# First recurrence of a small MetaFormer kernel: from residues mod 8 to residues mod 4, with its input seeded into PSUM by VectorE

## The diff under test

The first recurrence gets blocks of 4 tokens instead of 8: 64 blocks, so a step has 512 columns, in two chains of 256, and there are 12 steps instead of 17. The comparison is between step 7 and step 11. The identity products are gone: VectorE writes the normalised input of a step straight from the banks that hold Wx into the PSUM bank of that step, two steps ahead, and the product with V is added onto it (`start=False`). VectorE's two seeds of step s + 2 stand behind the sigmoids of step s, ahead of the copy and the additions to the residual stream, which now have 512 columns each. The layer before writes its sum to `xR` in another column order, the additions write to `xQ` (`x4`), and the next layer reads it there. The second recurrence keeps its 17 steps of two products; its signals for the normalised input now count halves of a step. The branch that walks token by token is kept in both.

```diff
+RES0 = NQ
+PASS0 = T // RES0
+STEPS0 = 3 * RES0
+CHAINS0 = [(0, H // 2), (H // 2, H)]
+EARLY0 = RES0 + 1
...
+        def place0(c, s):
+            return bank[:, 4 + 2 * c + s % 2, T * (s % RES0 // 2):T * (s % RES0 // 2) + T]
...
+        def state_sum(r, hs=(0, H)):
+
+            return (grid4(x4[:, r], hs), of_residue(xRf, r)[:, slice(*hs)], grid4(y4[:, r, 1:PASS0 + 1, :], hs))
...
+            def rnn0(k):
+                moments(0, k)
+                keep_busy(BUSY_BN[2], 7)
+                pe.wait_ge(S("y_guess"), 1)
+                for s_ in range(STEPS0):
+                    r = s_ % RES0
+                    for c in range(2):
+                        n0, n1 = blocks0(c)
+                        if s_ > 0:
+                            pe.wait_ge(S("step_y0"), 2 * (s_ - 1) + c + 1)
+                        pe.wait_ge(S("seeded"), 2 * s_ + c + 1)
+                        last_y = y4[:, RES0 - 1, n0:n1, :] if r == 0 else y4[:, r - 1, 1 + n0:1 + n1, :]
+                        mm(place0(c, s_), rvt[0], last_y, start=False, stop=True, skip_group_check=True)\
+                            .then_inc(S("step_ps0"), 1)
+
+                pe.wait_ge(S("x_early"), RES0)
+                centre_four(pe, k + 1, 0, x4, range(NQ))
+                pe.wait_ge(S("settled_rows"), 1)
+                full(bank[0:1, 3, 0:1], moved[:, 1:2], ones[:, 0:1]).then_inc(S("settled_sum"), 1)
+                centre_four(pe, k + 1, 1, x4, range(0, 2))
+                ln_spread(pe, ln_at(k + 1))
...
+            def rnn0(k):
+                deviation(0)
+                for s_ in range(STEPS0):
+                    if s_ == STEPS0 - 1:
+                        act.wait_ge(S("y_saved"), 1)
+                    for c in range(2):
+                        n0, n1 = blocks0(c)
+                        act.wait_ge(S("step_ps0"), 2 * s_ + c + 1)
+                        act.activation(y4[:, s_ % RES0, 1 + n0:1 + n1, :], place0(c, s_).rearrange("p (n g) -> p n g", g=G),
+                                       ACT.Sigmoid).then_inc(S("step_y0"), 1)
...
-                xc = grid_cols(xQf, k)
+                xc = grid_cols(xQf, k).rearrange("p (g h) j -> p j h g", g=G)
...
-                dve.tensor_tensor(xc, xc, flat(upd, k).rearrange("p (j n) -> p n j", j=4), ALU.add)\
+                dve.tensor_tensor(flat(xRf, k).rearrange("p (j h g) -> p j h g", j=4, g=G), xc,
+                                  flat(upd, k).rearrange("p (j g h) -> p j h g", j=4, g=G), ALU.add)\
                     .then_inc(S("x_tri"), 1)
...
+                def seed(c, s_):
+                    hs = slice(*CHAINS0[c])
+                    dve.tensor_scalar(place0(c, s_).rearrange("p (h k g) -> p h k g", k=CH, g=G),
+                                      bank[:, 0:CH, :].rearrange("p k (r h g) -> p r h k g", r=RES0, g=G)[:, s_ % RES0, hs],
+                                      rst[:, 7:8], rst[:, 9:10], ALU.mult, ALU.subtract).then_inc(S("seeded"), 1)
+
+                seed(0, 0)
+                seed(1, 0)
+                seed(0, 1)
+                dve.wait_ge(S("step_ps0"), 1)
+                seed(1, 1)
+                dve.tensor_scalar(rst[:, 10:11], rst[:, 9:10], -1.0, None, ALU.mult)
+
+                for s_ in range(STEPS0 - 1):
+                    for c in range(2):
+                        dve.wait_ge(S("step_y0"), 2 * s_ + c + 1)
+                        if s_ + 2 < STEPS0:
+                            seed(c, s_ + 2)
+                    if s_ == 2 * RES0 - 1:
+                        dve.tensor_copy(y4_old[:, :, :], y4[:, s_ % RES0, 1:PASS0 + 1, :]).then_inc(S("y_saved"), 1)
+                    elif s_ >= 2 * RES0:
+                        dve.tensor_tensor(*state_sum(s_ % RES0), ALU.add).then_inc(S("x_early"), 1)
+
+                def change(n0, n1):
+                    dve.tensor_tensor(y4_old[:, n0:n1, :], y4[:, RES0 - 1, 1 + n0:1 + n1, :], y4_old[:, n0:n1, :], ALU.subtract)\
+                        .then_inc(S("y_saved"), 1)
+
+                done = 2 * (STEPS0 - 1)
+                dve.wait_ge(S("y_saved"), 1)
+                dve.wait_ge(S("step_y0"), done + 1)
+                dve.tensor_tensor(*state_sum(RES0 - 1, CHAINS0[0]), ALU.add).then_inc(S("x_early"), 1)
+                change(*blocks0(0))
+                dve.wait_ge(S("step_y0"), done + 2)
+                change(*blocks0(1))
+                dve.wait_ge(S("y_saved"), 3)
+                link(dve.tensor_reduce(out=moved[:, 0:1], in_=y4_old.rearrange("p n g -> p (n g)"), axis=AX, op=ALU.max,
+                                       apply_absolute_value=True))
+                dve.tensor_scalar(moved[:, 1:2], moved[:, 0:1], -1.0 if force_steps else SETTLED, None,
+                                  ALU.is_le).then_inc(S("settled_rows"), 1)
+                dve.tensor_tensor(*state_sum(RES0 - 1, CHAINS0[1]), ALU.add).then_inc(S("x_early"), 1)
...
```

More of the change, by code:

```diff
@@ L614, in _, with add_states @@
             pool.sem_inc(S("b_zero"), 1)
[L617 to L620, removed]
+            def add_states():
+                pool.wait_ge(S("x_early"), EARLY0)
+                pool.wait_ge(S("verdict"), 1)
+                by_steps = pool.value_load(unsettled[0:1, 0:1], min_val=0, max_val=1)
                 with pool.If(by_steps != 0):
[L622 to L625, removed]
+                    pool.wait_ge(S("y_step0"), T + 1)
+                    for r in range(RES0):
+                        pool.tensor_tensor(*state_sum(r), ALU.add).then_inc(S("x_again0"), 1)
+                        pool.wait_ge(S("x_again0"), r + 1)
             pool.wait_ge(S("x_tri"), CH)
[L629 to L636, removed]
+            link(pool.memset(y4[:, RES0 - 1, 1:PASS0 + 1, :], 0.5))
+            link(pool.memset(y4[:, RES0 - 1, 0:1, :], 0.0))
+            pool.sem_inc(S("y_guess"), 1)
+            add_states()
             def experts():
@@ L653, in _ @@
             pool.wait_ge(S("x_moe"), 2 * CH)
-            guess(1)
+            for h in range(2):
+                link(pool.memset(y_[:, h, RES - 1, 1:PASS + 1, :], 0.5))
+                link(pool.memset(y_[:, h, RES - 1, 0:1, :], 0.0))
+            pool.sem_inc(S("y_guess"), 1)
             pool.wait_ge(S("x_back"), 2 * CH - 1)
@@ L1028, in rnn, with first_centre @@
                 full(bank[:, 5, 0:1], quarter, rst[:, 2:3]).then_inc(S("bn_var"), 1)
[L1029 to L1033, removed]
+            def first_centre(k):
+                centre_four(pe, k, 0, x4, range(NQ), signal=False)
+                centre_four(pe, k, 1, x4, range(0, 2))
+            def rnn0(k):
[18 more added lines that the diff above has]
+                ln_spread(pe, ln_at(k + 1))
+                pe.wait_ge(S("verdict"), 1)
+                by_steps = pe.value_load(unsettled[0:1, 0:1], min_val=0, max_val=1)
+                with pe.If(by_steps != 0):
+                    for r in range(RES0):
+                        last = full(bank[:, 4 + r, :], rwt[0], of_residue(xn[:, :], r))
+                    last.then_inc(S("v_step0"), 1)
+                    with pe.Fori(0, PASS0) as n4:
+                        for r in range(RES0):
+                            pe.wait_ge(S("y_step0"), n4 * RES0 + (r + 1))
+                            mm(bank[:, 2 + r % 2, 0:G], ident, z4[:, r, bass.ds(n4, 1), :], start=True, stop=False)
+                            y_at = y4[:, RES0 - 1, bass.ds(n4, 1), :] if r == 0 else y4[:, r - 1, bass.ds(n4 + 1, 1), :]
+                            mm(bank[:, 2 + r % 2, 0:G], rvt[0], y_at, start=False, stop=True).then_inc(S("v_step0"), 1)
+                    pe.wait_ge(S("x_again0"), RES0)
+                    first_centre(k + 1)
+                    full(bank[0:1, 3, 0:1], moved[:, 1:2], ones[:, 0:1]).then_inc(S("v_step0"), 1)
+                    pe.wait_ge(S("y_step0"), T + 2)
+                    full(bank[:, var_bank(ln_at(k + 1)), :], mean32, sq[:, ln_at(k + 1) % 2, :]).then_inc(S("v_step0"), 1)
@@ L1035, in place, with rnn1 @@
+            def rnn1(k):
+                moments(1, k)
+                last_rows(back_bank(1), ident, onto=False).then_inc(S("back_ps"), 1)
+                keep_busy(BUSY_BN[0], 6)
                 def place(s, h):
@@ L1039, in drive @@
                     mm(place(s, h), ident, z_[:, h, s % RES, :, :], start=True, stop=False)
[L1041 to L1045, removed]
+                pe.wait_ge(S("bn_rstd"), 2)
+                pe.wait_ge(S("y_guess"), 2)
                 for s_ in range(STEPS):
@@ L1076, in rnn @@
[L1076 to L1092, removed]
+                            mm(bank[:, 6 + r % 2, 0:G], rvt[1], y_at, start=False, stop=True).then_inc(S("v_step1"), 1)
@@ new lines, in rnn1 @@
+                    pe.wait_ge(S("y_step1"), T + 1)
+                    for r in range(RES):
+                        if r >= 1:
+                            pe.wait_ge(S("rows_again"), r)
+                        for g in range(G):
+                            to = bank[0:PASS, 4 + g // HALF, (g % HALF) * P:(g % HALF + 1) * P]
```

(89 more changed lines are left out.)

121 lines of the change are left out of this document (56 added, 65 removed).

## The computation

```python
    Wx = jnp.einsum('bti,hi->bth', x, W)
    flat = Wx.reshape(B * T, H)
    mean = jnp.mean(flat, axis=0)
    var = jnp.var(flat, axis=0)
    Wx = ((flat - mean) * jax.lax.rsqrt(var + BN_EPS) * gamma + beta).reshape(B, T, H)
    Vt = V.T
    def step(yt, wx_t):
        yt = jax.nn.sigmoid(wx_t + yt @ Vt)
        return (yt, yt)
    y0 = jnp.zeros((B, H), dtype=Wx.dtype)
    _, ys = jax.lax.scan(step, y0, jnp.swapaxes(Wx, 0, 1))
    return jnp.swapaxes(ys, 0, 1)
...
    t = t + _L1_ffn_ref(_ln_t(t), L1_ffn_W, L1_ffn_V, L1_ffn_gamma, L1_ffn_beta)
    x = _from_tokens(t, x)
    x = x + _L2_conv_ref(_ln_c(x), L2_conv_W)
```

## Baseline

| what | value |
|---|---|
| time, median of 3 | 355.37 us (354.14 to 356.04) |
| the profiled execution | 356.39 us, its span 354.6 us |
| PE busy | 321.2 us (91%) |
| DVE busy | 213.9 us (60%) |
| ACT busy | 191.2 us (54%) |
| POOL busy | 72.9 us (21%) |
| chain that ended last | PE 68%, DVE 12%, ACT 9% |
| first recurrence: first sigmoid starts, last starts | 217.1 us, about 231.8 us |
| in 218 to 232 us: PE, ACT, DVE busy | 13.73, 8.78, 7.17 us of 14.00 |

### One profiled run, no edit

The page is one execution under the profiler, slowest core; times in us unless marked ns, Lnnn a source line. Parts: engine busy times, 40 slices in busy tenths (PEclk is TensorE's granted clock), DMA queues, the critical chain, the costliest instruction groups (busy, mean ns, idle before and its releaser), DMA issues.

```text
span 354.6 us, 9939 instructions
## 1 busy us (share of the span) xinstructions
PE 321.2 (91%) x4254; PEld 220.6 (62%) x4254; DVE 213.9 (60%) x458; ACT 191.2 (54%) x417; POOL 72.9 (21%) x79
## 2 busy tenths in 40 slices
PE   6978999999999899989887999979999989998990
PEld 2445665656655788956655537957756757763980
DVE  5689957879974732134876766343437353444993
ACT  2898779898868530014395355654345425323650
POOL 4027688877660000100000000000003000000100
PEclk9999999999999999969999999999999999999996
DMA  7970000000007000003000000000000000000004
GB/s 219 151 213 4 2 2 2 4 4 2 5 22 157 2 4 4 4 3 62 2 0 2 2 0 3 0 5 2 2 0 2 0 2 2 3 2 1 2 0 121
DMA packets 7572, 8.99 MB, mean 25 GB/s; under 512 B 3856, under 2 KB 6816, under 8 KB 7200
## 3 DMA queue, kind: packets, MB, share of 16 engines
q1 hardware_dynamic: 5862, 7.28, 9.5%
q10 hardware_dynamic: 1664, 1.05, 1.0%
HBM read 5.70 MB, written 1.05 MB: 19 GB/s over the span
## 4 chain that ended last, share of the span: by engine, by line
PE 68%; DVE 12%; ACT 9%; issue 4%; DMA 4%; SPq 2%; DVEq 0%; ACTq 0%
PE bank L666 28%; PE bank L1125 6%; PE bank L286 6%; PE bank L1039 4%; PE bank L1050 4%; PE bank L280 4%; DMA arena<-in_w_spec 4%; PE bank L867 2%; PE bank L891 2%; PE bank L303 2%; SPq L530 2%; PE bank L1016 1%; PE bank L780 1%; PE bank L768 1%; PE bank L965 1%
## 5 line engine op out<-in xcount | busy, mean ns | idle before, releaser
L343 ACT ACTIVATE sq<-bank 128x512 f32<-128x512 f32 x33 | 19.5, 591 | 41.1 <-PE bank L280 30.4
L349 ACT ACTIVATE lnv<-bank 128x512 f32<-128x512 f32 x33 | 19.7, 596 | 39.3 <-PE bank L286 39.2
L666 PE MATMUL bank<-xn,sb_w_attn 128*128 128x512 f32 x64 | 34.5, 621 | 3.2 <-DVE attn_scratch L1625 1.8
L286 PE MATMUL bank<-sq,sb_consts 128*128 128x512 f32 x66 | 34.2, 608 | 0.4 <-ACT sq L343 0.4
L590 POOL COPY arena<-arena 64x512 f32<-64x512 f32 (+1 forms) x32 | 33.0, 1105 | 5.4 <-ACT arena L1313 4.6
L1125 PEld LDWEIGHTS bank<-arena,sb_w_late 128*128 128x128 f32 x180 | 23.5, 191 | 10.2 <-DVE arena L1923 6.7
L666 PE MATMUL bank<-arena 64*32 64x256 f32 (+4 forms) x450 | 25.6, 389 | 2.2 <-ACT arena L1313 1.3
L582 POOL TENSOR_TENSOR attn_scratch<-attn_scratch 128x512 f32<-128x512 f32 x16 | 20.4, 1272 | 33.2 <-DVE attn_scratch L1635 33.2
L1050 PE MATMUL bank<-arena,sb_w_late 128*128 128x128 f32 x136 | 26.4, 277 | 0.0
L1039 PE MATMUL bank<-arena,sb_consts 128*128 128x128 f32 x136 | 26.1, 276 | 0.0
L1125 PE MATMUL bank<-arena,sb_w_late 128*128 128x128 f32 (+1 forms) x180 | 25.8, 280 | 0.2 <-DVE arena L334 0.2
(11 more groups left out here) (220 smaller groups left out, 633.7 us busy)
## 6 DMA issues: line engine op xcount, KB each, us to landing
sb_w_late<-in_w_late SPq DMA_DIRECT2D x1, 1100.5 KB, 17.4
arena<-in_w_spec SPq DMA_DIRECT2D x4, 256.0 KB
arena<-arena SPq DMA_DIRECT2D x4, 256.0 KB, 4.2
arena<-fourier SPq DMA_DIRECT2D x1, 768.0 KB, 15.3
sb_w_attn<-in_w_attn SPq DMA_DIRECT2D x1, 641.0 KB, 7.6
xR<-in_x ACTq DMA_DIRECT2D x4, 128.0 KB, 3.2
xR<-in_x SPq DMA_DIRECT2D x4, 128.0 KB, 3.9
arena<-arena SPq DMA_DIRECT2D x4, 128.0 KB, 2.5
```

Of the source, the lines that this page charges most:

```text
L286: pe.matmul(bank[:, var_bank(i), :], mean32, sq[:, i % 2, :], start=True, stop=True)\
L343: act.activation(sq[:, i % 2, :], bank[:, centre_bank(i), :], ACT.Square).then_inc(S("ln_squared"), 1)
L349: act.activation(lnv[:, i % 2, :], bank[:, var_bank(i), :], ACT.Ln, bias=LN_EPS[norm_of(i)])\
L666: return mm(ps, lhsT, rhs, start=True, stop=True)
```

## A guess before measuring

One chain's latency, not TensorE, was to bound the first recurrence at 1.06 us a step, VectorE taking part back. Gains of 1.9 us there and about 0.25 in the second recurrence sum to 2.2: 353.2 us, range 351.0 to 355.4.

## On the chip

Slower: a run takes 110.1% more time than it did.

The changed kernel takes 747.31 us, median of 4 runs (745.64 to 747.54), against 355.71 us for the kernel before in 4 runs. The ratio is 2.101, 95% interval 2.093 to 2.109. The profiled execution took 747.54 us; its span is 745.7 us. Executions over 1.5% above the fastest of the same kernel are left out of every ratio here, but not of the medians, so that the two can differ by some tenths of a per cent.

The account below looks back on a forecast made before the run.

Parts of the forecast that it names:

- the right danger: First recurrence's comparison, after 8 and 12 contractions instead of 9 and 17: one element above 2^-20 means 256 single tokens; slower, 0.12.
- The price of the branch: Walking 256 tokens one by one after a failed comparison: at least half a microsecond each, kernel about 490 us or more.
- a round: First recurrence, one chain: product 0.50 us, sigmoid 0.38, handoffs 0.18, so 1.06 us a step; twelve end near 229.2 us.
- a sum of 512 columns: VectorE's additions behind the steps: about 0.7 us with contiguous operands; 1.1 us at the strided rate, losing nearly all but 0.5 us.
- the flag of the comparison: End of the first recurrence: flag near 231.9 us instead of 233.75, moving the next layer norm by the same 1.9 us.
- VectorE's work behind the last sigmoid: First recurrence's end: delayed last seeds (some 0.3 us), three and a half sums, two differences and a wider reduction take back gain.
- A seed: VectorE's write of a chain's normalised input: 0.45 us (0.32 at 128 columns), two filling 0.9 of each 1.06 us.
- finer signals: Second recurrence: finer signals give about 0.25 us.
- The forecast gain: Whole kernel: 1.9 us from the first recurrence and about 0.25 us from the second, summed to 2.2 us.

## Review

### Why the prediction was wrong

**The main cause.** The changed kernel is slower by 391.6 us because its comparison of two rounds finds the states of the first recurrence unsettled and a branch walks all 256 tokens one after the other. With the limit of that comparison raised to 2^-9 the branch was skipped and the kernel took 352.92 us, ratio 0.9945 (0.9898 to 0.9992) to the kernel before. Everything else in the change was worth 0.55%, about 1.9 us, in that kernel.

**Why the branch is entered: two faults, each enough by itself.** Every block of tokens starts from a guessed state, and each step from there is a contraction: it shrinks what is left of the error of the guess. The comparison asks whether enough steps lie behind it.

1. *One contraction too few.* The comparison now looks at the state after 8 steps from the guess; before, it was 9. With nothing changed but 16 steps for 17 in the old recurrence, the old kernel entered its branch too and took 636.94 us.
2. *Four more contractions lost in one of the two chains.* VectorE writes the normalised inputs of the first chain, its seeds, into PSUM banks 4 and 5, and TensorE is to add its products to them. Just ahead of that, TensorE writes the mean and the variance of the normalisation with `start=True` into one column of these two banks. The account that fits all runs is that the seeds were therefore overwritten on their first use instead of being added to. With the limit at 2^-10 the branch was still entered (747.11 us), at 2^-9 it wasn't: the largest change left is 1,024 to 2,048 times the limit of 2^-20. That fits 4 contractions in place of 8 ahead of the comparison: together with the old kernel, where 8 leave more than 2^-20 and 9 at most that, it means a shrinking by 4.0 to 6.7 times a contraction, if all shrink alike. A loss of three or five would fit this bracket too; four comes from the code, where a chain uses each of the four halves of its two banks for the first time in steps 0 to 3.

With a thirteenth step alone the kernel took 749.81 us; with the mean and the variance written by products as wide as the bank, alone, 747.22 us; with both 356.21 us and no branch. With the thirteenth step and, instead of the width, a delay at least as long as the wide products caused, it took 752.85 us. So the fault follows the columns written, and not the timing. It also agrees with what the Trainium skill states in "PSUM — Partial Sum Buffer", section "PSUM: the matmul accumulator", on the written-bits, which a group's first product clears for the whole bank. What the runs don't show is the bits themselves, or the lost seeds value by value; the link between the one-column products and the overwritten seeds is inferred from these runs.

**The forecast of the outcome.** The prediction was 353.2 us, with a chance of 0.12 for slower. It named the right danger, that states which haven't settled send the kernel through the tokens one by one, and then treated it as the unlikely side. The step that failed is this term: the sum that gave 353.2 us holds the branch at nothing, on no evidence that 8 contractions are enough where 9 had been. They were not, in the old layout either (636.94 us), and the term measured 391.6 us. The text already said that one contraction had been dropped, and nothing in the profile before said how far the old comparison was from its limit. A profile shows that a branch was skipped, not by how much. Nor did the prediction look at what `start=False` would add to, though the diff moved the first write of a PSUM region from TensorE to another engine.

**The price of the branch.** It was put at "at least half a microsecond" a token and about 490 us or more in all. Measured are 1.47 us a token: each of the two products of 8 columns takes 0.57 to 0.59 us at a granted clock of 0.50, the sigmoid 0.18 us; both products wait for the last sigmoid, and the sigmoid for both products. Between the first and the last of the 256 sigmoids lie 374 us (242.9 to 616.9); 10.9 us from the verdict to the first, and 11.7 us from the last to the next layer norm, add to it. The price of a token was too small by a factor of nearly three, and the prediction gave no working for it. The old kernel with 16 steps tells the parts. Its first tokens ran at a granted clock of 1.00 and came 0.83 to 0.85 us apart, so half a microsecond was too little even there. Once its clock was at 0.50, a token took 1.05 us. The rest, 0.42 us, goes with the order of the products: the old branch has the identity product ahead of the wait for the last state, the new one has it behind.

```profile
236.47 0.18 ACT L1475 ACTIVATE arena<-bank 128x8 f32 x1 [0.68 <-PE bank L1076]
237.32 0.18 ACT L1475 ACTIVATE arena<-bank 128x8 f32 x1 [0.68 <-PE bank L1076]
238.15 0.18 ACT L1475 ACTIVATE arena<-bank 128x8 f32 x1 [0.65 <-PE bank L1076]
```

**A step of the new recurrence.** The prediction put a round at 1.06 us and named a chain's latency, not TensorE's work, as the limit. That holds. With the limit at 2^-9 the timeline reads, for ScalarE, two sigmoids and the gap before them:

```profile
219.63 0.81 ACT L1500 ACTIVATE arena<-bank 128x256 f32<-128x256 f32 x2 [0.36 <-PE bank L1064]
220.80 0.82 ACT L1500 ACTIVATE arena<-bank 128x256 f32<-128x256 f32 x2 [0.36 <-PE bank L1064]
221.97 0.82 ACT L1500 ACTIVATE arena<-bank 128x256 f32<-128x256 f32 x2 [0.36 <-PE bank L1064]
```

A round is 1.17 us, 0.11 more than forecast; 12 of them are 14.0 us where the 17 old ones were 15.2. TensorE's weight loads for a round, here from the changed kernel, wait for a sigmoid each time, so TensorE isn't the limit (its matmul records read 12.55 of 13.00 us busy between 215 and 228 us, but their ends are modelled; the weight loads read 6.54):

```profile
217.86 0.73 PEld L1064 LDWEIGHTS bank<-arena,sb_w_late 128*128 128x128 f32 x4 [0.44 <-ACT arena L1500]
```

**VectorE behind the steps.** The prediction expected a sum of 512 columns at about 0.7 us, provided that its operands were contiguous, and the flag of the comparison near 231.9 us. The sum took 0.69 us, and the flag was written by 231.73 us (from 231.58), against 233.75 before. That the flag came out so close is partly luck, for two errors cancel. From the first product to the end of the last sigmoid the steps were to take 13.1 us (12 rounds of 1.06 us and 0.4 us that has no term of its own) and took 14.3 (old: 15.9), mainly since a round was 1.17 us and not 1.06. VectorE's work behind the last sigmoid was to take 2.7 us up to the flag and took 1.8 (old: 1.7). A seed took about 0.50 us and not 0.45. VectorE does take part in setting the pace toward the end, as forecast: in the kernel with the limit at 2^-9, the chain that ended last leaves TensorE at 223.1 us and runs through seeds, the copy and the sums.

```profile
223.56 1.00 DVE bank L1921 x2
224.56 0.33 DVE arena L1938
224.89 0.91 DVE bank L1921 x2
225.80 0.59 DVE xQ L1940
```

**The second recurrence.** It was credited with 0.25 us for its finer signals, and gave nothing: from the first normalised input to the verdict it takes 19.96 us before (328.46 to 348.42) and 19.99 us after (719.22 to 739.21). VectorE works there without a pause, first on the inputs and then on transposes, so starting a product sooner can't end the stage sooner.

**The sum without the branch.** The forecast gain, with no branch taken, was 2.2 us; skipping the branch gave a ratio of 0.9945 (0.9898 to 0.9992), which is 1.9 us with 1.7 to either side. But that kernel is not a valid form of the change: its comparison lets pass a chain that lost a round, and it was loosened to do so. It also needed an edit to ScalarE's counting: four counts that only the branch makes are waited for behind it, so by its code the changed kernel could not have finished without the branch. With both faults mended and the limit as it was, the kernel is slower than before by 0.5% (ratio 1.0054, 1.0009 to 1.0099): the thirteenth round costs 1.17 us, and the two wide products hold up VectorE by 0.74 and 0.75 us more than the narrow ones (1.29 for 0.55, 1.66 for 0.91), together 2.7 us against a gain of 1.9. Measured, the two kernels are 3.3 us apart by their medians (356.21 and 352.92) and 3.9 by their ratios; the intervals of the ratios, some 1.6 us to either side, leave room for the rest.

### What to carry to other kernels

When a change drops iterations in front of a data-dependent branch, ask first for the margin of the test, since the branch's price may dwarf all the rows that one can add up; the iterations counted here were one too few, for 391.6 us against a gain of 2. When another engine writes into PSUM what TensorE is then to add to, list the last `start=True` write of each bank and make sure that it covered every column used. And look for counters that only one side of a branch advances: a branch that is always entered hides a fault on the other side.

### What the runs showed of the hardware that was not expected

The granted clock stayed at 0.50 in both forms of the branch, although TensorE's recorded busy time was very different: 136.08 of 200 us in the changed kernel and 255.01 of 260 us in the old kernel with 16 steps.

```profile
238.00:438.00 200.00, 136.08 (x536) 124.06 (x536) 0.00 (x0) 27.15 (x138) 0.00 (x0) 0.50 0.00 0
```

```profile
238.00:240.00 2.00, 1.46 (x11) 1.19 (x10) 0.00 (x0) 0.53 (x3) 0.00 (x0) 1.00 0.00 0
240.00:241.00 1.00, 0.88 (x4) 0.85 (x4) 0.00 (x0) 0.18 (x1) 0.00 (x0) 0.61 0.00 0
241.00:242.00 1.00, 0.98 (x5) 0.93 (x4) 0.00 (x0) 0.18 (x1) 0.00 (x0) 0.50 0.03 8
...
240.00:500.00 260.00, 255.01 (x1002) 234.22 (x1002) 0.00 (x0) 44.33 (x251) 0.00 (x0) 0.50 0.00 0
```

The line by itself is the changed kernel's, the others those of the old kernel with 16 steps; the columns are the stretch, its length, the busy time of PE, PEld, DVE, ACT and POOL with their records, the granted clock, the DMA share and GB/s. The two kernels lost the full clock in different ways. In the changed kernel TensorE stood idle from 236.9 to 241.7 us ahead of the branch, and the clock read 0.67 between 239 and 240 us and 0.50 behind it. In the old kernel the branch began at 1.00, and the clock fell between 240 and 241 us while products of 8 columns ran, 0.88 us of that microsecond by the records. Products of 8 columns, nearly back to back by the records, neither kept the clock at 2.4 GHz nor brought it back. In the changed kernel it came back behind the branch, with products of 128 columns from 622.46 us on: 0.50 from 622 to 624 us, 0.74 from 624 to 626, and 1.00 from 626 to 628.
